# Cross-attention and feed-forward on one core: a new order for the roots, the rescaling of weights and the first fetches

## The diff under test

Four things are moved. GpSimd makes the two square roots of sequence 0's second norm after five early pieces and not after eight, and those of sequence 1's first norm (`roots_of(1, 0)`) after nine, ahead of pieces 9 to 11 and of the residual additions. ScalarE scales pieces 3 and 4 behind the second pair of exponentials and not between the two pairs, and piece 10 behind the rounding of the norm's output. Mask and selectors are fetched only when the identity has landed. Early pieces are no longer counted in `w_hi_done`, and the waits that kept that count in order go. Ten and four filler matmuls replace eight and five.

```diff
@@ -61,6 +61,8 @@
 
 
 EARLY = 12
+
+AHEAD = EARLY // 3
 LATER = CHUNKS - RING
 
 
@@ -482,7 +484,8 @@
                     pe.wait_ge(xn_lo_done, 2 * (b + 1))
                 if n == 0:
                     pe.wait_ge(a_done, OCTS)
-                pe.wait_ge(w_hi_done[kind], k + 1)
+                if k >= AHEAD:
+                    pe.wait_ge(w_hi_done[kind], k + 1 - AHEAD)
                 pe.wait_ge(w_lo_done[kind], k + 1)
                 if n > 0:
                     pe.wait_ge([tg_done, h_done][kind], n)
@@ -498,7 +501,8 @@
                 ring = LOADS[k][1]
                 if n % CHUNKS == 0 and n > 0:
                     pe.wait_ge(y_taken, 2 * b)
-                pe.wait_ge(w_hi_done[2], k + 1)
+                if k >= AHEAD:
+                    pe.wait_ge(w_hi_done[2], k + 1 - AHEAD)
                 pe.wait_ge(w_lo_done[2], k + 1)
                 pe.wait_ge(h_hi_done, n + 1)
                 pe.wait_ge(h_lo_done, n + 1)
@@ -553,10 +557,10 @@
                 sum_turn_input(j)
             for j in range(2):
                 sum_turn_attention(j)
-            warm(8)
+            warm(10)
             back(0, 1, 0)
             back(0, 1, 1)
-            warm(5)
+            warm(4)
             for n in range(STEPS):
                 step(n)
             for n in range(STEPS - LAG, STEPS):
@@ -683,9 +687,6 @@
             def round_weights(k, kind):
                 c, slot, free = LOADS[k]
                 dve.wait_ge(wd_done[kind], OCTS * (k + 1))
-                if 3 * (k - 1) + kind < EARLY:
-
-                    dve.wait_ge(w_lo_done[kind], k)
                 if free is not None:
                     dve.wait_ge([g_done, u_done, y_done][kind], [1, 1, 2][kind] * (free + 1))
                 dve.tensor_reduce(w_hi[:, slot, kind, :, :], w_raw[:, kind, k % RAW, :, :].unsqueeze(3), AX.X,
@@ -803,9 +804,6 @@
             def round_weights(k, kind):
                 c, slot, free = LOADS[k]
                 act.wait_ge(wd_done[kind], OCTS * (k + 1))
-                if 3 * (k - 1) + kind < EARLY:
-
-                    act.wait_ge(w_lo_done[kind], k)
                 if free is not None:
                     act.wait_ge([g_done, u_done, y_done][kind], [1, 1, 2][kind] * (free + 1))
                 act.activation(w_hi[:, slot, kind, :, :], w_raw[:, kind, k % RAW, :, :], ACT.Copy).then_inc(w_hi_done[kind], 1)
@@ -840,6 +838,8 @@
                         act.wait_ge(h_done, n)
                         act.activation(h_hi[:, (n - 1) % H_BUFS, :], h[:, (n - 1) % 2, :], ACT.Copy).then_inc(h_hi_done, 1)
 
+
+            act.wait_ge(in_ident, 16)
             act.dma_start(mask_raw[:, :], mask).then_inc(in_mask, 16)
             act.dma_start(sel_raw[:, 0:HALVES, 0:2 * 32], sel[:, 0:HALVES, 0:2 * 32]).then_inc(in_sel, 16)
             act.wait_ge(in_mask, 16)
@@ -862,13 +862,12 @@
             act.wait_ge(mask_scaled, 1)
             half_exponent(0, 0)
             half_exponent(0, 1)
-            early(3, 4)
             half_exponent(1, 0)
             half_exponent(1, 1)
-            early(5, 6, 7, 8, 9, 10)
+            early(3, 4, 5, 6, 7, 8, 9)
             high_half(0, 0)
             high_half(0, 1)
-            early(11)
+            early(10, 11)
             for n in range(STEPS):
                 step(n)
             act.wait_ge(h_done, STEPS)
@@ -929,7 +928,7 @@
 
             def low(k, kind):
                 slot = LOADS[k][1]
-                pool.wait_ge(w_hi_done[kind], k + 1)
+                pool.wait_ge(w_hi_done[kind], k + 1 - AHEAD)
                 pool.tensor_tensor(w_lo[:, slot, kind, :, :], w_raw[:, kind, k % RAW, :, :], w_hi[:, slot, kind, :, :].bitcast(F32),
                                    ALU.subtract).then_inc(w_lo_done[kind], 1)
 
@@ -937,11 +936,13 @@
 
                 k, kind = divmod(m, 3)
                 pool.wait_ge(wd_done[kind], OCTS * (k + 1))
-                pool.tensor_copy(w_hi[:, LOADS[k][1], kind, :, :], w_raw[:, kind, k % RAW, :, :]).then_inc(w_hi_done[kind], 1)
-                low(k, kind)
+                hi = w_hi[:, LOADS[k][1], kind, :, :]
+                link(pool.tensor_copy(hi, w_raw[:, kind, k % RAW, :, :]))
+                pool.tensor_tensor(w_lo[:, LOADS[k][1], kind, :, :], w_raw[:, kind, k % RAW, :, :], hi.bitcast(F32),
+                                   ALU.subtract).then_inc(w_lo_done[kind], 1)
 
             def attention(slot):
-                if slot - 1 in TURN:
+                if slot - 1 in TURN and TURN[slot - 1] != (1, 0):
                     roots_of(*TURN[slot - 1])
                 if slot - 2 in VALUE:
                     add_attention(VALUE[slot - 2])
@@ -985,11 +986,14 @@
             pool.tensor_copy(rowsel[:, :, :, :], pick[:, :, :].unsqueeze(3).broadcast_to([P, 4, 2, T])).then_inc(sel_done, 1)
             pool.wait_ge(in_scl, 16)
             pool.tensor_scalar(scl[:, :, 2, :], scl[:, :, 2, :], 0.5, None, ALU.mult).then_inc(scl_done, 1)
-            for m in range(8):
+            for m in range(5):
                 early(m)
             root_of(2)
             root_of(3)
-            for m in range(8, EARLY):
+            for m in range(5, 9):
+                early(m)
+            roots_of(1, 0)
+            for m in range(9, EARLY):
                 early(m)
             half_add(0)
             half_add(1)
```

## The computation

```python
x = x + attention(layernorm(x), ctx, ctx, mask)      # 4 x 256 x 512
g = layernorm(x) @ dequant(w1).T                     # 512 -> 1792
u = layernorm(x) @ dequant(w3).T
x = x + (silu(g) * u) @ dequant(w2).T                # 1792 -> 512
```

## Baseline

| what | before |
|---|---|
| median of 3 runs | 335.84 us (335.57 to 336.48) |
| profiled execution | 336.5 us, span 334.7 us |
| TensorE busy | 320.5 us, 96% of the span |
| VectorE, ScalarE, GpSimd busy | 178.5, 191.8, 185.8 us |
| TensorE, 38 to 50 us | busy 9.34 of 12.00 us, granted clock 0.90 |
| TensorE, 70 to 110 us | busy 40.00 of 40.00 us, granted clock 1.00 |
| one early piece on GpSimd (cast and subtraction) | 0.61 and 1.28 us |
| scaling one piece on ScalarE (four activations), and rounding it | 1.27 us, 0.63 us |
| a 256 KB weight fetch, from issue to landing | 2.9 us (median, 0 to 40 us) |
| first input tile, from issue to landing | 1.18 to 5.58 us |
| `early` pieces 5, 7, 8, 9 done on GpSimd | 29.26, 33.08, 37.03, 38.95 us |

### Its profile

One profiled execution on the slowest core, in us unless ns is written; L12 is line 12 of the kernel. 1 busy time (PEld: TensorE's weight loads), 2 busy tenths in 40 slices (PEclk: granted clock), 3 DMA queues, 4 the chain that ended last, 5 costly groups with the idle time before them and its releaser, 6 DMA issues.

```text
span 334.7 us, 7599 instructions
## 1 busy us (share of the span) xinstructions
PE 320.5 (96%) x2857; PEld 294.6 (88%) x2858; DVE 178.5 (53%) x393; ACT 191.8 (57%) x535; POOL 185.8 (56%) x231
## 2 busy tenths in 40 slices
PE   6889769999999999999999999999999999999995
PEld 3666659899899999988999999988999999999995
DVE  2727456668567836647747546647735423333332
ACT  2479657967877423576556513676556415666630
POOL 3559995867577920355565810364557513666550
PEclk9999797999999999999999999999999999999999
DMA  6744445546524311112122311122222403233001
GB/s 150 247 113 110 135 137 149 147 122 168 141 72 128 95 63 63 33 37 90 65 64 66 94 33 65 31 49 79 66 68 75 112 0 89 70 96 95 1 2 64
DMA packets 30676, 29.15 MB, mean 87 GB/s; under 512 B 12976, under 2 KB 19504, under 8 KB 30640
## 3 DMA queue, kind: packets, MB, share of 16 engines
q1 hardware_dynamic: 29136, 28.34, 29.8%
q10 hardware_dynamic: 1504, 0.33, 0.5%
HBM read 26.56 MB, written 2.10 MB: 86 GB/s over the span
## 4 chain that ended last, share of the span: by engine, by line
PE 82%; DVE 6%; ACT 4%; POOL 3%; issue 3%; DMA 1%; SPq 0%; DVEq 0%; POOLq 0%
PE f_ps L491 16%; PE f_ps L492 15%; PE f_ps L493 15%; PE f_ps L509 8%; PE f_ps L510 7%; PE f_ps L511 7%; PE s_ps L458 2%; PE s_ps L437 2%; PE s_ps L446 2%; ACT w_raw L801 2%; PE s_ps L461 2%; PE s_ps L330 2%; PE s_ps L339 2%; DMA xs<-xr_dram 1%; POOL w_lo L933 1%
## 5 line engine op out<-in xcount | busy, mean ns | idle before, releaser
L933 POOL TENSOR_TENSOR w_lo<-w_raw,w_hi 128x512 fp32r<-128x512 f32 x87 | 111.6, 1289 | 34.8 <-DVE w_hi L691 33.3
L491 PE MATMUL f_ps<-xn_hi,w_hi 128*128 128x256 f32 x448 | 129.8, 290 | 0.7 <-DVE tg L665 0.4
L493 PE MATMUL f_ps<-xn_lo,w_hi 128*128 128x256 f32 x448 | 127.4, 284 | 0.0
L492 PE MATMUL f_ps<-xn_hi,w_lo 128*128 128x256 f32 x448 | 127.2, 284 | 0.0
L801 ACT ACTIVATE w_raw<-w_raw,scl 128x128 f32<-128x128 f32 x348 | 107.9, 391 | 0.0
L491 PEld LDWEIGHTS f_ps<-xn_hi,w_hi 128*128 128x128 f32 x448 | 85.7, 191 | 8.6 <-issue 8.6
L492 PEld LDWEIGHTS f_ps<-xn_hi,w_lo 128*128 128x128 f32 x448 | 85.3, 190 | 0.0
L493 PEld LDWEIGHTS f_ps<-xn_lo,w_hi 128*128 128x128 f32 x448 | 84.9, 190 | 0.0
L953 POOL TENSOR_TENSOR h_lo<-h,h_hi 128x256 fp32r<-128x256 f32 x56 | 41.3, 737 | 71.5 <-ACT h_hi L841 69.2
L665 DVE SCALAR_TENSOR_TENSOR tg<-th,f_ps 128x256 f32<-128x256 f32 x56 | 23.5, 420 | 76.0 <-ACT th L832 75.9
L509 PE MATMUL f_ps<-h_hi,w_hi 128*128 128x256 f32 x224 | 64.0, 286 | 0.0
(11 more groups left out here) (129 smaller groups left out, 302.7 us busy)
## 6 DMA issues: line engine op xcount, KB each, us to landing
w_raw<-w_dram SPq DMA_DIRECT2D x87, 256.0 KB, 2.7
xs<-xr_dram SPq DMA_DIRECT2D x8, 256.0 KB, 4.1
out_dram<-xs SPq DMA_DIRECT2D x8, 256.0 KB, 2.3
kt<-kd_dram SPq DMA_DIRECT2D x28, 32.0 KB, 2.6
vp<-vd_dram SPq DMA_DIRECT2D x16, 16.0 KB, 2.4
e<-mask_dram ACTq DMA_DIRECT2D x1, 128.0 KB, 2.6
kt<-kd_dram ACTq DMA_DIRECT2D x4, 32.0 KB, 2.9
scl<-scales_dram SPq DMA_DIRECT2D x1, 84.0 KB, 2.7
```

Source lines behind the costliest of these rows:

```text
L491: pe.matmul(dst, w_hi[:, ring, kind, o, :], xn_hi[:, b % 2, o, :], start=(o == 0), stop=False)
L492: pe.matmul(dst, w_lo[:, ring, kind, o, :], xn_hi[:, b % 2, o, :], start=False, stop=False)
L493: last = pe.matmul(dst, w_hi[:, ring, kind, o, :], xn_lo[:, b % 2, o, :], start=False, stop=(o == OCTS - 1))
L933: pool.tensor_tensor(w_lo[:, slot, kind, :, :], w_raw[:, kind, k % RAW, :, :], w_hi[:, slot, kind, :, :].bitcast(F32), ALU.subtract).then_ ...
```

## Forecast, written ahead of the run

TensorE was taken to bound the kernel from about 55 us on, norms and weight supply before that; step 2 coming 7.7 us later (early start included) plus 0.3 us at the front gave 343.8 us, range 340.0 to 347.0 us.

## On the chip

The edit cost 3.7% of the run time.

The changed kernel takes 348.61 us (median of 6 runs, 347.59 to 349.48) against 335.98 us for the kernel before (6 runs, 335.57 to 336.52): ratio 1.0372, 95% interval 1.0351 to 1.0394. It is 12.6 us slower. The profiled execution took 347.99 us with a span of 346.0 us, 11.3 us more than the 334.7 us of before.

A forecast was written before the change was run, and what follows sets the result against it.

The forecast's parts named there:

- The supply term: Steps 0 and 1: late weight pieces 12 and 15 delay both tanh; step 2 starts near 58 us, 7.7 us later.
- The early start: Ahead of step 0: earlier roots of the second norm and one filler less start step 0 about 1.7 us sooner.
- The front term: Start of the kernel: later fetched mask and keys shift it by -0.3 to +1.0 us, taken as +0.3 us.
- The way to the other side: Piece 12 lands in time, 1.7 us and 2.9 us of waiting saved: 331.2 us; faster by over 0.3%: 0.11.

## Afterwards

### Why the direction was right and the size wrong

**The main cause, forecast and shown.** The prediction said that the weights would pay for the early roots: piece 5 is split behind sequence 0's roots, so piece 11 and the eight issues behind it are late, so piece 12 is late, and ScalarE works on it ahead of the tanh of step 0; sequence 1's statistics and roots, piece 9, the fetch of piece 15 and the tanh of step 1 follow in that order. The trace after has each link in its place, with TensorE waiting 6.15 us and 5.38 us for the two gates. That this is the main cause is shown by the run that changed only ScalarE's order, the tanh of steps 0 and 1 ahead of the two pieces: 340.38 us against 348.61 us, 8.2 us of the 12.6 us, with GpSimd's new order left as it was.

That ScalarE can't pass the piece it waits for is seen in its timeline, where it idles 4.56 us ahead of piece 12 while the sums for the tanh of step 0 were ready near 40.9 us, the end of the last of their 12 matmuls. The Trainium skill, page "TensorE: Matmul & The Clock Gate", section "Architectural detail: the array is 16× 32×32, not 1× 128×128", calls the queues of ScalarE and VectorE strictly first in, first out. By that rule the trace agrees, with 4.56 us beside it.

SyncE shows the same: its first key issue stands at 38.45 us, right behind the fetch of piece 11 that had waited for piece 5, although the keys' own buffer had been free since the start. The Trainium skill, page "DMA: Bandwidth & Descriptors", section "🔬 Anatomy of one DMA — SWDGE (gpsimd) path", says that a wait on a semaphore happens on the issuing sequencer before dispatch and not in the DMA engines. This trace agrees for SyncE's queue, with the 38.45 us. With the eight key and value issues put behind the next chunk's weights the kernel took 343.35 us, 5.3 us less, and 4.2 us of that lie between the starts of steps 0 and 2.

**The supply term, right in size.** The prediction had step 0 start 1.7 us sooner and step 2 start 7.7 us later, which makes the stretch between them 9.4 us longer. It measured 21.61 us against 12.07 us, 9.54 us longer, and 21.62 us again with mask and selectors fetched at once. In that run the links inside came where they had been forecast, so the size is no luck: the tanh of step 0 at 45.26 us (forecast 45.7 us), the roots of sequence 1 done at 50.01 us (50.4 us), step 2 at 57.74 us (58 us).

**The early start, right.** The prediction had step 0 start 1.7 us sooner by the early roots and one filler less. With mask and selectors fetched at once, step 0 started at 36.12 us against 38.21 us, 2.1 us sooner. Of these, 0.6 us lie ahead of the first scores (11.56 us against 12.16 us); from there to step 0 it was 24.56 us against 26.05 us, 1.5 us less. How much of that is the roots and how much the moved scaling on ScalarE was not measured.

**The front term, mis-sized: the step that failed.** For mask and keys fetched later the prediction took +0.3 us within -0.3 and +1.0 us. The runs give 3.9 us: 344.68 us with mask and selectors fetched at once, against 348.61 us. The prediction gave no working for that size. ScalarE issues half of the first keys behind the copy of the selectors, which waits for mask and selectors to land, so the keys go out late with them. Those four issues began at 7.19 us and not 3.56 us, took 4.9 us to land (median) and not 2.9 us, and TensorE stood 2.2 us at the first scores. It then ran the second set of scores in 2.09 us instead of 1.17 us. Nothing hid this, as the first scores, the norm, the roots and piece 5 are one chain: with mask and selectors at once step 0 came 3.1 us sooner, and the stretch behind it stayed 21.6 us. With this term at 3.9 us the sum would have been 347.4 us.

**The clock behind the waits, left out.** Between step 2 and the first output 0.9 us were added (80.66 us against 79.72 us); the prediction had nothing there. They arise in step 2, as its first product with w2 shows, before and after:

```profile
56.01 0.28 PE L509 MATMUL f_ps<-h_hi,w_hi 128*128 128x256 f32 x1
```

```profile
67.54 0.28 PE L513 MATMUL f_ps<-h_hi,w_hi 128*128 128x256 f32 x1
```

From the start of step 2 (50.28 us and 60.84 us) that is 5.73 us before, at a mean granted clock of 0.70, and 6.70 us after, at 0.58, with TensorE busy all the time in both. Behind its wait TensorE runs at the lower clock in both kernels, matmuls 0.21 us apart, but before they come 0.12 us apart again 4.4 us after the start of step 2, and after only 5.6 us behind it. With sequence 1's roots put back, so that TensorE waited 1.27 us and 0.36 us ahead of step 2 and not 5.38 us, the same stretch took 4.25 us at a granted clock of 1.00. ScalarE waits once more for a weight fetch in the changed kernel, 2.26 us up to 66.42 us, but TensorE does not stand still for it: it is busy for 9.16 of 9.16 us from 60.84 to 70 us. With these 0.9 us too the sum would have been 348.3 us.

**The way to the other side.** If piece 12 landed in time the time was to be 331.2 us. It did not land in time. Even with the tanh ahead of it and mask and selectors fetched at once the kernel took 336.35 us and not less than before, since VectorE's rounding of piece 13, ahead of sequence 1's norm, waits 4.82 us on the same late weights. Where the fetches are on time and the roots early, no run was made.

### What to carry to other kernels

A piece of work that frees a buffer is also the start of a later fetch: before it is put behind something else, follow the fetch through the issuing queue to the engine that consumes it, and look at what stands behind it there in program order. Moving a short operation of 0.6 us ahead costs little on its own engine, but if its input is late it makes everything behind it wait too; here weight pieces 5 to 7 came to stand behind sequence 0's roots and pieces 9 to 11 behind sequence 1's. A fetch delayed on purpose delays also every issue behind it on the same queue, here half of the first keys by 3.6 us, so the last fetch of that queue is the one to weigh against its need.

### What the runs showed of the hardware that was not expected

The four key fetches of 32 KB on ScalarE's queue landed 4.7 to 5.2 us after issue when they went out at 7.2 to 9.2 us, and 2.7 to 4.1 us in the kernel before, where they went out at 3.6 to 5.6 us. The DMA engines were 0.97 busy from 7 to 14 us in the one and 0.89 from 3.5 to 9.7 us in the other; whether that makes the difference was not tested. The loss from the late keys also varied between executions: the wait at the first scores was 2.2, 3.5, 2.3, 2.9 and 1.6 us in five profiled executions of kernels with the late fetch. The six times of the changed kernel lie 1.9 us apart, those of the kernel before 0.95 us.

The idle stretches cost clock as well. Behind the waits of 6.15 us and 5.38 us the granted clock of the changed kernel was 0.50 from 60.84 to 66.36 us, the lower of its two levels (1.2 GHz). In the kernel before, behind waits of 2.53 us and 0.35 us, it was 0.59 from 50.28 to 54.47 us, a shorter stretch. The difference between the two makes the 0.9 us that no wait of the trace shows.
